# Lending half of the bag rows of two fields to SP and ACT, and ScalarE's copies and relus to VectorE

## The edit

Of the last two fields of every 128 samples, GpSimd fetches bag positions 4 to 7 only. Positions 0 to 3 are fetched one row at a time, SP taking one field and ACT the other: for each sample the engine loads the row numbers from a small index tile into registers and issues one 256-byte DMA per row. Both begin a pass's rows when the pass before is pooled, since the tile `shared` that takes them is single. SP's weight pieces are issued between the samples. VectorE takes over the copies of the turned chunks, after it has summed the last field of the pass, and the relus; ScalarE keeps the sigmoid, whose input VectorE copies out of PSUM. The gather slots go from 13 to 12. TensorE's waits change with the names of what it waits for.

```diff
+    LENT = (4, 4)
+    LAST = CHUNKS - 1
+    OWN = FIELDS - FPC
+    SLOTS = 12
+    LOADED = 4
+    QUARTERS = 4
+    QUARTER = P // QUARTERS
...
+        def indices_of(engine, tile, s, units):
+            _, vals = nc.values_load_multi_w_load_instructions(
+                tile[s:s + 1, 0:units * LOADED], engines=[engine], min_val=0, max_val=VOCAB - 1,
+                skip_runtime_bounds_check_because="every index names a row of the table")
+            return vals
...
+                    if g == LAST:
+                        pool.wait_ge(fields_pooled, BASE + fields_before(p, units))
+                        pool.sem_inc(fields_begun, 1)
+                        for b in range(LENT[f], BAG):
+                            column(shared[:, u, f, :], b, idx, u, col + b).then_inc(pool_landed[u][f], 16)
+                    else:
+                        freed = n - SLOTS + 1 if n >= SLOTS else n - SLOTS + 1 - FPC
+                        if n < SLOTS and units == WIDE:
+                            freed = n - SLOTS + 1 - WIDE * FPC
+                        pool.wait_ge(fields_pooled, fields_before(p, units) + (BASE + freed))
+                        pool.sem_inc(fields_begun, 1)
+                        for b in range(BAG):
+                            column(rows[:, n % SLOTS, :], b, idx, u, col + b).then_inc(rows_landed[n % SLOTS], 16)
...
-                    dve.wait_ge(rows_landed[n % SLOTS],
-                                rows_before(p, units) + (n // SLOTS + 1) * BAG * 16)
+                    if g == LAST:
+                        if LENT[f] < BAG:
+                            dve.wait_ge(pool_landed[u][f], (p + 1) * ((BAG - LENT[f]) * 16))
+                        for q in range(QUARTERS):
+                            lent_landed = (sp_landed, act_landed)[f][u][q]
+                            dve.wait_ge(lent_landed, (p + 1) * (LENT[f] * QUARTER * 16))
+                        source = shared[:, u, f, :]
+                    else:
+                        dve.wait_ge(rows_landed[n % SLOTS],
+                                    rows_before(p, units) + (n // SLOTS + 1) * BAG * 16)
+                        source = rows[:, n % SLOTS, :]
                     nc.vector.tensor_reduce(
                         out=pooled[:, g, u, f * DIM:(f + 1) * DIM],
-                        in_=rows[:, n % SLOTS, :].rearrange("p (b d) -> p d b", b=BAG),
+                        in_=source.rearrange("p (b d) -> p d b", b=BAG),
                         axis=AX_X, op=ALU.add).then_inc(fields_pooled, 1)
             def one_pass(p, units, early, after, after_units):
                 pool_fields(p, units, early, units * FIELDS)
                 N = units * P
+                for k in range(CHUNKS):
+                    dve.wait_ge(chunks_turned, p * CHUNKS + (CHUNKS + k + 1))
+                    nc.vector.tensor_copy(feat[:, k, 0:N], turned[:, k % 2, 0:N]).then_inc(feat_copied, 1)
                 blocks = done = 0
...
+                for i in range(2 * BLOCKS):
+                    blk, down = i // 2, i % 2
+                    for m in range(COLS[i]):
+                        if down:
+                            n = blk * CHUNKS + m
+                            total = sums[:, (OUT0[i] + m) % 2, 0:N]
+                            col = VEC0[BLOCKS + blk] + m
+                            dve.wait_ge(feat_summed, p * RES + (n + 1))
+                            nc.vector.scalar_tensor_tensor(
+                                out=total, in0=total, scalar=vecs[:, col:col + 1], in1=feat[:, m, 0:N],
+                                op0=ALU.add, op1=ALU.add).then_inc(residual_added, 1)
+                            dve.wait_ge(residual_added, p * RES + (n + 1))
+                            nc.vector.tensor_scalar_max(feat[:, m, 0:N], total, 0.0).then_inc(feat_ready, 1)
+                        else:
+                            total = sums[:, (OUT0[i] + m) % 2, 0:N] if i else first_sum[:, m, 0:N]
+                            col = VEC0[blk] + m
+                            dve.wait_ge(hidden_summed, p * HID + (HID0[blk] + m + 1))
+                            nc.vector.tensor_scalar(
+                                out=hidden[:, m, 0:N], in0=total, scalar1=vecs[:, col:col + 1],
+                                scalar2=0.0, op0=ALU.add, op1=ALU.max).then_inc(hidden_ready, 1)
+                        if i:
+                            blocks += ROWS[i]
                         if after is not None:
                             due = fields_due(blocks, units)
                             pool_fields(after, after_units, done, due)
                             done = due
+                dve.wait_ge(logit_summed, p + 1)
+                dve.wait_ge(prob_ready, p + 1)
+                nc.vector.tensor_copy(logits[:, 0:N], first_sum[0:1, 0, 0:N]).then_inc(logits_copied, 1)
...
+            def load_own_idx(p, units):
+                src = r_x[bass.ds(first_sample(p, units), units * P), FIELDS - 1, 0:LOADED]
+                act.dma_start(idx_act[:, 0:units * LOADED].rearrange("s (u b) -> s u b", u=units),
+                              src.rearrange("(u s) b -> s u b", s=P)).then_inc(idx_act_loaded, 16)
+            load_own_idx(0, WIDE)
...
+            act.sem_inc(prob_ready, 1)
+            def fetch(p, units):
+                act.wait_ge(idx_act_loaded, p * 16 + 16)
+                act.wait_ge(fields_pooled, BASE + fields_before(p, units))
+                act.sem_inc(act_fetch_begun, 1)
+                for s in range(P):
+                    row_of = indices_of(ACT_ENGINE, idx_act, s, units)
+                    for u in range(units):
+                        for b in range(LENT[1]):
+                            act.dma_start(shared[s:s + 1, u, 1, b * DIM:(b + 1) * DIM],
+                                          table[bass.ds(row_of[u * LOADED + b], 1), :]
+                                          ).then_inc(act_landed[u][s // QUARTER], 16)
+            def finish(p, units):
                 N = units * P
...
-                nc.scalar.activation(prob[:, 0:N], first_sum[0:1, 0, 0:N], ACT.Sigmoid,
+                act.wait_ge(logits_copied, p + 1)
+                nc.scalar.activation(prob[:, 0:N], logits[:, 0:N], ACT.Sigmoid,
                                      bias=head_bias[:, :]).then_inc(prob_ready, 1)
...
...
+            fetch(0, WIDE)
+            act.wait_ge(vec_rows_loaded, VEC_DMAS * 16)
+            with act.Fori(1, WIDE_PASSES) as p:
+                load_own_idx(p, WIDE)
+                fetch(p, WIDE)
+                finish(p - 1, WIDE)
+            load_own_idx(WIDE_PASSES, 1)
+            fetch(WIDE_PASSES, 1)
+            finish(WIDE_PASSES - 1, WIDE)
+            with act.Fori(WIDE_PASSES + 1, PASSES) as p:
+                load_own_idx(p, 1)
+                fetch(p, 1)
+                finish(p - 1, 1)
+            finish(PASSES - 1, 1)
...
+            def next_piece(p, j, more):
+                if j + WSLOTS < PIECE_COUNT or more:
+                    piece_used(p, j)
+                    load_piece((j + WSLOTS) % PIECE_COUNT)
+            def fetch(units, s):
+                row_of = indices_of(SP_ENGINE, idx_sp, s, units)
+                for u in range(units):
+                    for b in range(LENT[0]):
+                        sp.dma_start(shared[s:s + 1, u, 0, b * DIM:(b + 1) * DIM],
+                                     table[bass.ds(row_of[u * LOADED + b], 1), :]
+                                     ).then_inc(sp_landed[u][s // QUARTER], 16)
+            def stage(p, units, after, after_units, before, step):
+                sp.wait_ge(idx_sp_loaded, p * 16 + 16)
+                sp.sem_inc(sp_fetch_begun, 1)
+                for s in range(P):
+                    fetch(units, s)
+                    if before is not None and s % step == step - 1 and s // step < PIECE_COUNT:
+                        next_piece(before, s // step, True)
+                    if s == P * 2 // 3 and after is not None:
+                        sp.wait_ge(fields_pooled, fields_before(p, units) + (BASE + IDX_HALF * units * FPC))
+                        load_idx(after, after_units, 0)
+                assert before is None or P // step >= PIECE_COUNT
                 if after is not None:
...
+                    load_own_idx(after, after_units)
+                    sp.wait_ge(fields_pooled, fields_before(p, units) + (BASE + units * FIELDS))
+                    load_idx(after, after_units, 1)
             load_idx(0, WIDE, 0)
+            load_own_idx(0, WIDE)
             load_idx(0, WIDE, 1)
             for j in range(WSLOTS):
                 load_piece(j)
...
+            stage(0, WIDE, 1, WIDE, None, None)
+            with sp.Fori(1, WIDE_PASSES - 1) as p:
+                stage(p, WIDE, p + 1, WIDE, p - 1, 6)
+            stage(WIDE_PASSES - 1, WIDE, WIDE_PASSES, 1, WIDE_PASSES - 2, 6)
+            stage(WIDE_PASSES, 1, WIDE_PASSES + 1, 1, WIDE_PASSES - 1, 10)
```

(74 more changed lines are left out.)

## The computation

```python
def reference(r_x, emb_table, w1_0, b1_0, w2_0, b2_0, ..., lin_w, lin_b):
    V, D, F, L = 125000, 64, 26, 8        # r_x is (2048, 26, 8); HIDDENS = (1024, 1024, 512); all f32
    pooled = emb_table[x].sum(axis=2)     # 8 rows of 64 numbers summed for each sample and field
    feat = pooled.reshape(x.shape[0], -1) # 2048 x 1664
    for w1, b1, w2, b2 in ((w1_0, b1_0, w2_0, b2_0), (w1_1, b1_1, w2_1, b2_1), (w1_2, b1_2, w2_2, b2_2)):
        h = jax.nn.relu(feat @ w1 + b1)
        feat = jax.nn.relu(h @ w2 + b2 + feat)
    return jax.nn.sigmoid(feat @ lin_w + lin_b)
```

## Baseline

| | |
|---|---|
| time | 4268.26 us |
| span of the profiled execution | 4274.2 us |
| GpSimd (POOL) busy | 3148.3 us, 74% |
| TensorE (PE) busy | 2085.2 us, 49% |
| VectorE (DVE) busy | 570.0 us, 13% |
| ScalarE (ACT) busy | 277.3 us, 6% |
| queue of the indirect DMAs (q0) | 106496 packets, 109.26 MB |
| queue of SP's loads (q1) | 127072 packets, 308.42 MB |

### Profiler output for the unedited kernel

One profiled execution on the slowest core, in us unless ns is written; L12 is line 12 of the kernel. 1 busy time (PEld: TensorE's weight loads), 2 busy tenths in 40 slices (PEclk: granted clock), 3 DMA queues, 4 the chain that ended last, 5 costly groups with the idle time before them and its releaser, 6 DMA issues.

```text
span 4274.2 us, 27895 instructions
## 1 busy us (share of the span) xinstructions
PE 2085.2 (49%) x9803; PEld 1759.2 (41%) x9803; DVE 570.0 (13%) x768; ACT 277.3 (6%) x671; POOL 3148.3 (74%) x3334
## 2 busy tenths in 40 slices
PE   0111299113971149711595116941279312896619
PEld 0101187102861138501484105831168201776619
DVE  0011011011111011111111101111112101121201
ACT  0000011000110001100011000100011000111101
POOL 7777777777777777777777777777777777777770
PEclk9555599556995569855798558975589655998859
DMA  4112145122452124421344213432145221455524
GB/s 155 27 27 58 28 154 187 28 58 59 140 169 59 26 71 129 169 59 26 94 124 150 59 26 124 142 103 59 26 127 161 82 58 27 139 183 187 207 58 161
DMA packets 233877, 419.67 MB, mean 98 GB/s; under 512 B 59444, under 2 KB 89477, under 8 KB 233733
## 3 DMA queue, kind: packets, MB, share of 16 engines
q1 hardware_dynamic: 127072, 308.42, 19.5%
q0 software_dynamic: 106496, 109.26, 13.0%
q10 hardware_dynamic: 164, 0.05, 0.0%
HBM read 417.50 MB, written 0.01 MB: 98 GB/s over the span
## 4 chain that ended last, share of the span: by engine, by line
POOL 61%; issue 20%; PE 18%; DMA 1%; POOLq 0%; DVE 0%; ACT 0%; DVEq 0%
POOL rows L185 61%; PE sums L328 17%; PE first_sum L295 1%; DMA rows<-in_emb_table,idx_b 0%; DVE pooled L210 0%; POOLq L181 0%; DMA rows<-in_emb_table,idx_a 0%; PE first_sum L343 0%; POOLq L183 0%; PE turned L275 0%; DMA idx_a<-in_r_x 0%; ACT feat L393 0%; POOLq L100 0%; POOLq L190 0%; DVE presum L233 0%
## 5 line engine op out<-in xcount | busy, mean ns | idle before, releaser
L185 POOL DMA_INDIRECT rows<-in_emb_table,idx_a x1792 | 1695.0, 946 | 548.7 <-issue 545.6
L185 POOL DMA_INDIRECT rows<-in_emb_table,idx_b x1536 | 1452.6, 946 | 468.4 <-issue 467.8
L275 PE MATMUL turned<-ident,pooled 128*128 128x128 f32 x208 | 64.7, 406 | 2164.4 <-DVE pooled L210 2121.9
L275 PEld LDWEIGHTS turned<-ident,pooled 128*128 128x128 f32 x208 | 31.2, 189 | 2196.7 <-DVE pooled L210 2149.1
L328 PE MATMUL sums<-hidden,weights 128*128 128x256 f32 (+1 forms) x4680 | 930.3, 358 | 0.0
L328 PEld LDWEIGHTS sums<-hidden,weights 128*128 128x128 f32 x4680 | 804.1, 190 | 125.6 <-issue 34.6
L210 DVE TENSOR_REDUCE pooled<-rows 128x64 f32<-128x512 f32 x416 | 420.7, 1018 | 2430.3 <-DMA rows<-in_emb_table,idx_b 1679.0
L328 PE MATMUL sums<-feat,weights 128*128 128x256 f32 (+1 forms) x2808 | 544.0, 356 | 0.0
L295 PE MATMUL first_sum<-feat,weights 128*128 128x256 f32 (+1 forms) x1872 | 525.9, 452 | 12.2 <-ACT feat L393 12.2
L328 PEld LDWEIGHTS sums<-feat,weights 128*128 128x128 f32 x2808 | 485.0, 190 | 56.4
L295 PEld LDWEIGHTS first_sum<-feat,weights 128*128 128x128 f32 x1872 | 432.3, 256 | 89.5 <-issue 11.2
(11 more groups left out here) (8 smaller groups left out, 1.3 us busy)
## 6 DMA issues: line engine op xcount, KB each, us to landing
weights<-in_w SPq DMA_DIRECT2D x27, 3584.0 KB
weights<-in_w SPq DMA_DIRECT2D x27, 3072.0 KB
weights<-in_w SPq DMA_DIRECT2D x18, 3328.0 KB
weights<-in_w SPq DMA_DIRECT2D x18, 1664.0 KB
rows<-in_emb_table,idx_a POOLq DMA_INDIRECT x1792, 2.5
rows<-in_emb_table,idx_b POOLq DMA_INDIRECT x1536, 2.4
weights<-in_w SPq DMA_DIRECT2D x9, 1792.0 KB
weights<-in_w SPq DMA_DIRECT2D x9, 1536.0 KB
```

Of the source, the lines that this page charges most:

```text
L185: pool.indirect_dma_start(out=rows[:, s, b * DIM:(b + 1) * DIM], out_offset=None, in_=table, in_offset=bass.IndirectOffsetOnAxis(ap=idx[:, ...
L275: last = nc.tensor.transpose(turned[:, k % 2, u * P:(u + 1) * P], pooled[:, k, u, :], ident[:, :])
```

## Timing with the edit

Change in run time: +9.6%.

The changed kernel took 4684.94 us (median of four runs, 4656.94 to 4687.2; why the fastest was 28 us below the median stays open) against 4268.52 us: by the means of the runs 1.096 times the time before, 95% interval 1.0932 to 1.0988. The predicted 4185 us were on the wrong side; the time lies near the 4700 us of the way that the prediction named for the other side. The profiled execution's span went from 4274.2 to 4685.4 us.

A forecast was written before the change was run, and what follows sets the result against it. The prediction took GpSimd's gathers to bound the kernel: 4268 us, less 160 for fewer gathers, plus 30 for the unoverlapped first matrix and 45 for the narrow passes, gave 4183; it predicted 4185 us, range 4120 to 4700.

The forecast's parts named there:

- the way that the prediction named for the other side: SP's lent rows at 0.5 us through register loads, 564 us per wide pass, end every pass: about 4700 us; slower 0.41.
- GpSimd's gathers bound the kernel before: On GpSimd, 3,328 gathers at 1.251 us each, from the start to 4165 us with no wait on another engine.
- 128 fewer of them: On GpSimd, 16 gathers fewer per wide pass and 8 per narrow one, 128 in all: 160 us saved.
- the lent rows must fit beside 501 us of gathers: In a wide pass, SP's and ACT's 1,024 row DMAs each, plus SP's weight pieces, just fit into 501 us.
- the price of a row: On SP and ACT, one lent row with register loads and address arithmetic takes 0.35 to 0.42 us.
- the rest of the sum: Wide passes of 501 us, 30 us added at the end, about 45 us in the two narrow passes.
- The first matrix that no longer overlaps: At the end, after the gathers, 96 matmuls at 0.21 us, or twice that at the low clock, add about 30 us.
- The weight pieces: On SP, twelve weight pieces per wide pass at 4.3 us each take 52 us.
- The narrow passes: In the two narrow passes, SP's half time for twelve pieces and its late start add about 45 us.

## Review

### Why the prediction was wrong

**Main cause.** Each pass ended when SP and ACT had issued their single rows, not when GpSimd had finished its gathers. A wide pass needs 1,024 rows from each of them. ACT took 4.29 us for a sample of eight rows, 0.54 us a row and 549 us a pass, and with its other work between passes the pass took 557 us; GpSimd's 400 gathers at 1.25 us need 501. With three rows lent instead of four, ACT needed 448 us, GpSimd set the wide passes again, and the kernel took 4218.3 us: 1.2% faster than before the change instead of 9.6% slower. With nothing lent and all else kept it took 4292.82 us.

**What was right.** GpSimd's gathers bound the kernel before, at 1.25 us each, and 128 fewer of them are worth about 160 us if nothing else ends the passes. That the lent rows must fit beside 501 us of gathers was the right question. The way named for the other side, lent rows at 0.5 us because of register loads that end every pass, is the mechanism that happened. That its 4700 us came so close is in part luck: it took a row at 0.5 us and added 52 us of SP's weight pieces, 564 us a pass, where ACT's rows cost 0.54 us with 8 us of other work, 557 us, and SP's pieces hardly counted.

**The step that failed** is the price of a row, put at 0.35 to 0.42 us with register loads and address arithmetic included, which no row of the profile before showed. It was 0.54 us on ACT and 0.53 on SP. ACT, which has no weight pieces to issue, could have spent 501 / 1024 = 0.49 us on a row and overran that too. The issue itself was well read: 0.23 us before, 0.235 us after. With its two register instructions and the gaps a row comes every 0.39 us, inside the range. What the estimate left no room for is the load of the eight row numbers, 0.84 us on ACT and 0.80 on SP for each sample, and the first issue behind it, which takes 0.48 us instead of 0.23. Spread over eight rows they add (0.84 + 0.24) / 8 = 0.135 us. With the row numbers loaded once per pass, so that the first sample's rows are fetched for all 128, and the address instruction of most rows gone with them, the same 1,024 issues took 374 us, 0.37 us a row and so inside the range, and the kernel 4185.96 us, the time that was predicted for the whole change. There the rest of the sum held too: the wide passes took 500 us (501 reckoned), the two narrow ones together 52 us more than 200 gathers each need (45 reckoned), and the end grew by 24 us (30 reckoned). How the 1.36 us that a sample lost there, from 4.29 to 2.93, divide between load and register arithmetic was not tried apart; by the durations in the changed kernel the load and the slower first issue account for 1.08 us.

The Trainium skill, in "Runtime: NRT & Kernel Launch", section "Instruction fetch mechanics", puts a load of registers at about 200 ns for each register even in bulk; the page speaks of loads from HBM. Here the numbers came from an on-chip tile, eight in 0.84 us, so 0.105 us each, and four in 0.60 us, 0.15 us each: less than on the page, and not in proportion to the count. No run here loads them from HBM. That the load is not hidden the trace shows: in a wide pass the loads held 19.6% of the chain of waits.

**Where the 411 us of longer span went.** The seventh wide pass was pooled at 3915.6 us instead of 3648.4, 267 us later. The two narrow passes took 320 us each instead of 260, 120 us together. There a sample has four rows but still its own load, 0.60 us, so a row costs 0.6 us and ACT's 512 rows took 315. The end behind the last pooling took 129.8 us instead of 105.5, 24 us. Together 411 us.

**The terms on the side.** The first matrix that no longer overlaps was put at 30 us and cost 24; with nothing lent the end was also 129 us, so this loss belongs to VectorE's copies after the last sum, not to the lent rows. Two errors in that term nearly cancel. It counted 96 matmuls at 0.21 us, or twice that at the low clock; the trace has 16 matmul instructions a chunk, 192 in twelve chunks. And 0.21 us was already a price near the lower clock, with 0.59 granted in the 3.6 us of that chunk; at the upper level, 1.00, sixteen of them took 1.79 us in the end of the changed kernel, 0.11 each.

The weight pieces were put at 4.3 us of SP's time each, the mean of the four at the start. In the kernel before those four took 0.54, 0.56, 5.4 and 10.8 us to issue, and the other 104 took 0.37 each. Between the rows a piece took 0.41 us, so SP had about 47 us more of a wide pass than was reckoned. It still finished only 4 us ahead of ACT in the third pass, at 1677.5 us against 1681.2, and in the first pass, which it began later, it was last, at 568.9 against 554.7.

The narrow passes were put at 45 us beyond their share of the 160, for SP's weight pieces and its late start. They lost 120 us against the kernel before, 140 against what their 200 gathers need. ACT's rows came last in both, at 4233.4 and 4553.5 us, with SP's at 4224.0 and 4539.8: the price of a row again.

**What it was not.** It was not VectorE with the copies and relus: with them and nothing lent, the last pooling came 6 us earlier than before the change. It was not late data: the third pass was pooled 2.4 us after ACT had issued its last row. It was not contention between the row DMAs of SP and ACT: with ACT lending alone its samples took 4.28 us against 4.29, and the kernel 4657.01 us. It was not GpSimd, whose gathers took 944 ns against 946; its 416 us of waiting for free slots followed from VectorE's wait for the lent rows.

The Trainium skill, in "SBUF — State Buffer", section "SBUF: two separate sides", warns that some VectorE instructions lock GpSimd out while it writes descriptors for its own DMAs. If VectorE's new work were of that kind, it could have slowed the gathers. The trace shows nothing of it for the operations used here: VectorE was busy for 828.9 us against 570.0, and a gather took 944 ns against 946.

### What to carry to other kernels

When work moves from one engine to the instruction streams of others, price the whole stream per item: the issue, its register instructions, and above all the load that brings the addresses into registers, which here made the difference between 0.39 and 0.54 us a row. Then compare the sum per pass with the engine that is relieved, and give each helper the share that fits with some room: three rows of four made the kernel 1.2% faster than before, all four 9.6% slower. Where the items lent gate the end of a stage, the helper that is last counts, and what it does between stages adds to it: here the sigmoid, its store and an index load put ACT's next row 6.7 us behind the pooling.

### What was not expected of the hardware

- The load of eight registers from an on-chip tile took a median of 840 ns on ACT and 797 ns on SP; in the narrow passes, with four numbers, 599 and 567 ns.
- The first DMA issue behind such a load took 0.47 to 0.48 us, the next ones 0.23, on the same queue with the same shape.
- SP's weight loads of some 3 MB took 0.47, 0.57, 4.4 and 11.5 us to issue when four followed each other at the start, and 0.41 us when row DMAs stood between them.
